# A largest eigenvalue by eleven matrix squarings and a power applied to a vector, in place of twelve squarings and a quotient of traces

### What is the reference?

```python
h = jnp.maximum(_layernorm(x, axis=-1), 0.0)
x = x + _L0_gnn_ref(h, adj, ...)
h = jnp.maximum(_layernorm(x, axis=-1), 0.0)
x = x + _L1_gnn_ref(h, adj, ...)
h = jnp.maximum(_layernorm(x, axis=-1), 0.0)
x = x + _L2_gnn_ref(h, adj, ...)
h = jnp.maximum(_layernorm(x, axis=-1), 0.0)
x = x + _L3_gnn_ref(h, adj, adj, ...)

# in _L3_gnn_ref
eig = jnp.linalg.eigvalsh(L)
lam_max = eig[-1] + 1e-08
L_norm = 2.0 * L / lam_max - jnp.eye(N, dtype=L.dtype)
xp = jnp.einsum('mn,bnf->bmf', L_norm, x)
h = xp @ Wc + bc
```

### What does the change do?

Twelve squarings and the quotient product (52 blocks) become eleven squarings (44 blocks). The eight blocks in the slots of the second pass and the trace taken at their end are gone. The same places before the LSTMs and before the third layer still take a trace, and a new one is taken inside the third layer. The last squaring stands where the quotient stood; ScalarE copies its four blocks out and sums their rows at the same time. These row sums are the vector that the power is applied to once more: TensorE multiplies it, repeated over 128 columns, by the power, so that every partition holds the resulting row. ScalarE copies the row and sums its squares, VectorE multiplies it by the rows of the adjacency and by the identity, and `lam` is the quotient of two such sums. The final product with ones now stands behind the aggregation of both graphs, where it stood behind that of the first.

```diff
-SQUARINGS = 12
+SQUARINGS = 11
...
-E_BN1, E_PASS, E_BN2, E_LN1, E_LSTM, E_LN2, E_LN3 = (0, 4), (4, 12), (12, 16), (16, 24), (24, 36), (36, 48), (48, 52)
-PASS_SLOT = 5
-NORMED = (3, 6, 9)
+E_BN1, E_BN2, E_LN1, E_LSTM, E_LN2, E_LN3 = (0, 4), (4, 8), (8, 16), (16, 28), (28, 40), (40, 44)
+NORMED = (4, 7, 9)
...
-BLOCKS_BY_ACT = [n for n in range(NT * SQUARINGS) if (n % 2 == 0 and not E_PASS[0] <= n < E_PASS[1] and not E_LSTM[0] <= n < E_LSTM[1])]
+BLOCKS_BY_ACT = [n for n in range(NT * SQUARINGS) if n >= E_LN3[0] or n % 2 == 0 and not E_LSTM[0] <= n < E_LSTM[1]]
...
+            if s == SQUARINGS - 1:
+                a.activation(eig_dst(s)[:, r, :], bank(EIG[n % 2]), ACT.Copy, accum_out=row_sums[:, r:r + 1]).then_inc(e_act, 1)
...
                 def heads():
-                    for k in range(OWN):
-                        act_norm_relu(act, LN_L3 + k, 0, k, hn[:, k])
+                    act_blocks(act, E_LN3)
+                    act_norm_relu(act, LN_L3, 0, 0, hn[:, 0])
+                    act.wait_ge(e_vec, 1)
+                    a.activation(vec_row, bank(EIG[1]), ACT.Copy).then_inc(e_row, 1)
+                    act.wait_ge(e_row, 1)
+                    a.activation(GA[:, 1, 2, :], vec_row, ACT.Square, accum_out=den).then_inc(e_den, 1)
+                    act_norm_relu(act, LN_L3 + 1, 0, 1, hn[:, 1])
...
+                def vector_applied(tiles):
+                    if tiles[0] == 0:
+                        dve.wait_ge(e_row, 1)
+                    for m in tiles:
+                        v.scalar_tensor_tensor(GA[:, 0, m, :], vec_row, 1.0, adjT[:, m, :], ALU.mult, ALU.mult, accum_out=applied[:, m:m + 1])
+                        last = v.scalar_tensor_tensor(GA[:, 1, 0, m * P:(m + 1) * P], vec_row[:, m * P:(m + 1) * P], 1.0, ident, ALU.mult, ALU.mult,
+                                                      accum_out=eig_vec[:, m:m + 1])
+                    if tiles[-1] == NT - 1:
+                        step(last)
+                        v.scalar_tensor_tensor(GA[:, 1, 1, 0:NT], applied, 1.0, eig_vec, ALU.mult, ALU.mult, accum_out=num).then_inc(nd_ok, 1)
...
                 def laplacian():
                     own_moments(LN_L3, 1)
+                    dve.wait_ge(e_act, act_kept(E_LN3[1]))
+                    v.tensor_copy(start_vec[:], row_sums).then_inc(e_start, 1)
                     rows_split(2, 0)
-                    dve_blocks(dve, (E_LN3[0] + 2, E_LN3[1]))
-                    quotient_sums()
+                    vector_applied((0, 1))
                     rows_split(2, 1)
+                    vector_applied((2, 3))
...
                     for k in range(OWN):
                         t.matmul(bank(3 * k + 1), w("L2_w2_loop"), h1F[:, k, :], start=True, stop=False)
+                        if k == 0:
+                            pe_norm(pe, NORMED[2])
                         pe_block(pe, n + 4 + k)
...
                 def heads():
+                    pe.wait_ge(e_start, 1)
+                    for m in range(NT):
+                        last = t.matmul(bank(EIG[1]), start_vec[:, m:m + 1].to_broadcast([P, P]), eig_src(SQUARINGS)[:, m, :], start=m == 0, stop=m == NT - 1)
+                    last.then_inc(e_vec, 1)
                     for k in range(OWN):
                         over_nodes_split(bank(4 * k), hnH[:, k], hnL[:, k], stop=False, pe=pe, parts=2 * (2 * OWN + k))
-                        if k == 0:
-                            pe.wait_ge(nd_ok, 1)
-                            t.matmul(bank(7)[:, 0:2], ones[:], num_den, start=True, stop=True).then_inc(nd_ps, 1)
+                    pe.wait_ge(nd_ok, 1)
+                    t.matmul(bank(EIG[0])[:, 0:1], ones[:], num, start=True, stop=True).then_inc(nd_ps, 1)
```

More of the change, by code:

```diff
@@ L147, in build @@
         lamI = sb("lamI", [P, P])
+        start_vec = sb("start_vec", [P, NT], F32R)
         Dg = sb("Dg", [P, NT, P])
@@ L154, in build @@
         aggS = sb("aggS", [P, 2, NODES])
-        rowsum, colsum, deg, dinv, rabs, any_, num_parts, den_parts, trace_parts = (tiny[:, NT * i:NT * i + NT] for i in range(9))
+        rowsum, colsum, deg, dinv, rabs, any_, applied, eig_vec, trace_parts = (tiny[:, NT * i:NT * i + NT] for i in range(9))
         rmax, shift, rshift, trace, inv_trace, norm_scale, lam = (tiny[:, 9 * NT + i:9 * NT + i + 1] for i in range(7))
-        num_den = tiny[:, 9 * NT + 8:9 * NT + 10]
+        den, num = (tiny[:, 9 * NT + 7 + i:9 * NT + 8 + i] for i in range(2))
+        row_sums = tiny[:, 9 * NT + 9:9 * NT + 9 + NT]
         NB = adjN
@@ L192, in build @@
             XW = sb("XW", [P, OWN, NODES], where=late)
+        vec_row = GA[:, 1, 3, :]
         vT = sb("vT", [P, OWN, NT, D])
@@ L264, in build @@
             sem(n) for n in ("rabs_ok", "rmax_ok", "rmaxT_ok", "c11_ok", "shift_ps", "rshift_ok", "pa_scaled", "pa_ok"))
-        e_done, e_act, e_dve, e_trace, e_sum, e_total, e_scale = (
-            sem(f"eig_{n}") for n in ("done", "act", "dve", "trace", "sum", "total", "scale"))
+        e_done, e_act, e_dve, e_trace, e_sum, e_total, e_scale, e_start, e_vec, e_row, e_den = (
+            sem(f"eig_{n}") for n in ("done", "act", "dve", "trace", "sum", "total", "scale", "start", "vec", "row", "den"))
         stacked = [[sem(f"stacked{k}_{pair}") for pair in range(HEADS // 2)] for k in range(OWN)]
@@ L434, in act_block @@
             act.wait_ge(e_done, n + 1)
-            a.activation(eig_dst(s)[:, r, :], bank(EIG[n % 2]), ACT.Copy, scale=norm_scale if s in NORMED else 1.0).then_inc(e_act, 1)
+            if s == SQUARINGS - 1:
+                a.activation(eig_dst(s)[:, r, :], bank(EIG[n % 2]), ACT.Copy, accum_out=row_sums[:, r:r + 1]).then_inc(e_act, 1)
+            else:
+                a.activation(eig_dst(s)[:, r, :], bank(EIG[n % 2]), ACT.Copy, scale=norm_scale if s in NORMED else 1.0).then_inc(e_act, 1)
         def act_blocks(act, blocks):
@@ L462, in dve_block @@
             dve.wait_ge(e_done, n + 1)
-            if s == SQUARINGS:
-                quotient(r)
-            elif s in NORMED:
+            if s in NORMED:
                 v.tensor_scalar(eig_dst(s)[:, r, :], bank(EIG[n % 2]), norm_scale, None, ALU.mult).then_inc(e_dve, 1)
@@ L481, in probs_kept @@
                 eng.wait_ge(at_pd, by_dve)
[L483 to L487, removed]
         with nc.Block() as block:
@@ L971, in second_pass @@
                     for i in range(GRAPHS):
-                        if i == GRAPHS - 1:
-                            dve_scale(dve, NORMED[0])
                         dve.wait_ge(y_ok, i + 1)
@@ L978, in second_pass @@
                             rank1_factors(i // 2 - 4)
[L979 to L983, removed]
                     dve.wait_ge(bn2_stats, GRAPHS)
@@ L1020, in layer1 @@
                         dve_block(dve, E_LN1[0] + NT + 2 * k + 1)
-                    dve_trace(dve, NORMED[1])
-                    dve_scale(dve, NORMED[1])
+                    dve_trace(dve, NORMED[0])
+                    dve_scale(dve, NORMED[0])
                 def cell_state(k, n):
@@ L1060, in lstm @@
                         cell_state(1, n)
-                    dve_trace(dve, NORMED[2])
+                    dve_trace(dve, NORMED[1])
                     hidden(1, len(CELLS) - 1)
@@ L1067, in lstm @@
                         if k == 0:
-                            dve_scale(dve, NORMED[2])
+                            dve_scale(dve, NORMED[1])
                     dve_block(dve, E_LN2[0] + 1)
[L1071 to L1074, removed]
+                def vector_applied(tiles):
[8 more added lines that the diff above has]
+                        v.scalar_tensor_tensor(GA[:, 1, 1, 0:NT], applied, 1.0, eig_vec, ALU.mult, ALU.mult, accum_out=num).then_inc(nd_ok, 1)
                 def layer2():
@@ L1086, in layer2 @@
                         dve_block(dve, E_LN2[0] + NT + 3 + 2 * k)
+                        if k == 0:
+                            dve_trace(dve, NORMED[2])
+                            dve_scale(dve, NORMED[2])
                     dve_block(dve, E_LN2[0] + 2 * NT + 3)
@@ L1093, in layer2 @@
                             own_moments(LN_L3, 0)
-                            dve_blocks(dve, (E_LN3[0], E_LN3[0] + 2))
                 def laplacian():
                     own_moments(LN_L3, 1)
+                    dve.wait_ge(e_act, act_kept(E_LN3[1]))
+                    v.tensor_copy(start_vec[:], row_sums).then_inc(e_start, 1)
                     rows_split(2, 0)
-                    dve_blocks(dve, (E_LN3[0] + 2, E_LN3[1]))
-                    quotient_sums()
+                    vector_applied((0, 1))
                     rows_split(2, 1)
+                    vector_applied((2, 3))
                     dve.wait_ge(nd_ps, 1)
-                    step(v.reciprocal(lam, bank(7)[:, 1:2]))
-                    step(v.tensor_tensor(lam, lam, bank(7)[:, 0:1], ALU.mult))
+                    dve.wait_ge(e_den, 1)
+                    step(v.reciprocal(lam, den))
```

(10 more changed lines are left out.)

### What did one profiled run look like?

The page is one execution under the profiler, slowest core; times in us unless marked ns, Lnnn a source line. Parts: engine busy times, 40 slices in busy tenths (PEclk is TensorE's granted clock), DMA queues, the critical chain, the costliest instruction groups (busy, mean ns, idle before and its releaser), DMA issues.

```text
span 365.1 us, 4947 instructions; the slowest of 8 cores (361.6 to 365.1 us)
## 1 busy us (share of the span) xinstructions
PE 320.3 (88%) x1639; PEld 228.5 (63%) x1639; DVE 227.0 (62%) x758; ACT 190.2 (52%) x413; POOL 87.1 (24%) x128
## 2 busy tenths in 40 slices
PE   1789999999889998799988999799998879888882
PEld 1756666666434545586476979666766755666752
DVE  1886888744778766812154374790248585899766
ACT  3166667664387552424535455454223146989750
POOL 0655676542000000200000010020011160055542
PEclk9999999999999999899999999989999987999997
DMA  7999000000000000000000000000000035500001
GB/s 180 292 324 333 19 0 1 3 0 0 0 2 1 0 0 1 2 0 0 2 0 0 3 0 0 2 1 0 2 1 0 2 84 133 131 0 2 3 3 57
DMA packets 4681, 14.43 MB, mean 40 GB/s; under 512 B 816, under 2 KB 1456, under 8 KB 4272
## 3 DMA queue, kind: packets, MB, share of 16 engines
q1 hardware_dynamic: 4656, 14.12, 13.4%
HBM read 10.45 MB, written 0.52 MB: 30 GB/s over the span
## 4 chain that ended last, share of the span: by engine, by line
PE 71%; DVE 16%; issue 4%; ACT 3%; POOL 3%; DMA 2%; SPq 0%; DVEq 0%; ACTq 0%; POOLq 0%
PE PS L412 9%; PE PS L1287 8%; PE PS L1363 7%; PE PS L1304 7%; PE PS L348 6%; PE PS L350 6%; PE PS L349 6%; PE PS L364 3%; PE PS L1376 3%; DVE ST L304 3%; DMA X<-in_x 2%; PE PS L1519 2%; PE PS L356 2%; POOL RSTD L318 2%; PE PS L1470 2%
## 5 line engine op out<-in xcount | busy, mean ns | idle before, releaser
L412 PE MATMUL PS<-powers 128*128 128x512 f32 x208 | 66.0, 445 | 8.1 <-DVE powers L468 3.3
L318 POOL TENSOR_TENSOR RSTD<-VE,MHALF 128x4 f32<-128x4 f32 (+2 forms) x26 | 28.3, 1087 | 113.3 <-DVE NMEAN L313 113.3
L412 PEld LDWEIGHTS PS<-powers 128*128 128x128 f32 x208 | 38.5, 193 | 26.4 <-issue 9.7
L348 PE MATMUL PS<-mats,hnL 128*128 128x512 f32 x88 | 41.9, 477 | 3.1 <-DVE hnL L1011 1.5
L617 ACT ACTIVATE GA<-PS,GB 128x128 f32<-128x128 f32 (+3 forms) x72 | 27.4, 425 | 29.0 <-PE PS L1376 16.6
L349 PE MATMUL PS<-mats,hnH 128*128 128x512 f32 x88 | 35.5, 404 | 0.0
L350 PE MATMUL PS<-mats,hnH 128*128 128x512 f32 x88 | 35.5, 403 | 0.0
L337 ACT ACTIVATE hn<-XR,NBIAS,RSTD 128x128 f32<-128x128 f32 x56 | 22.9, 484 | 21.2 <-POOL NBIAS L327 21.2
L927 DVE BATCH_NORM_STATS2 bst<-H 128x6 f32<-128x512 f32 x32 | 20.6, 685 | 19.4 <-ACT H L573 19.4
L468 DVE CAST powers<-PS 128x512 fp32r<-128x512 f32 x26 | 17.9, 687 | 21.1 <-PE PS L412 21.0
L1287 PE MATMUL PS<-aggS,W 128*128 128x512 f32 x64 | 30.0, 594 | 0.0
(11 more groups left out here) (237 smaller groups left out, 604.6 us busy)
## 6 DMA issues: line engine op xcount, KB each, us to landing
XR<-in_x SPq DMA_DIRECT2D x7, 512.0 KB, 14.8
W<-in_blocks SPq DMA_DIRECT2D x1, 3008.0 KB, 28.1
powers<-qk SPq DMA_DIRECT2D x12, 128.0 KB, 2.3
mats<-qk SPq DMA_DIRECT2D x12, 128.0 KB, 2.3
adjT<-in_adjT SPq DMA_DIRECT2D x1, 1024.0 KB, 6.7
adjN<-in_adjN SPq DMA_DIRECT2D x1, 1024.0 KB, 13.5
ROW<-in_rows SPq DMA_DIRECT2D x1, 704.0 KB, 19.0
X<-in_x SPq DMA_DIRECT2D x1, 512.0 KB, 8.9
```

The source lines that it names most:

```text
L318: g.tensor_tensor(ln_of(RSTD, j), ln_of(VE, j), MHALF[:, 0:LN_TILES[j]], ALU.pow).then_inc(ln_rstd, 1)
L348: t.matmul(ps, low[:, m, :], matH[:, m, :], start=start and m == 0, stop=False)
L412: last = t.matmul(bank(EIG[n % 2]), eig_src(s)[:, m, r * P:(r + 1) * P], eig_src(s)[:, m, :], start=m == 0, stop=m == NT - 1)
```

### What were the times without the change?

| | before |
|---|---|
| median of 3 runs | 366.55 us (366.3 to 367.22) |
| profiled execution, its own time | 366.87 us |
| its span, slowest core | 365.1 us |
| TensorE matmul busy | 320.3 us (88%), 1639 products |
| VectorE busy | 227.0 us (62%) |
| ScalarE busy | 190.2 us (52%) |
| GpSimd busy | 87.1 us (24%) |
| share of the chain that ended last | TensorE 71%, VectorE 16%, issue 4%, ScalarE 3%, GpSimd 3%, DMA 2% |
| squaring products (line 412) | 208, 66.0 us busy |

### What did the forecast say?

The prediction took TensorE's end-to-end products to bound the second pass. From 366.55 us it took 8.3 us off and added 1.3 and 1.0 us: 360.5 us, with 358.6 to 362.8 us for 8 times in 10.

### Faster or slower?

The kernel now needs 1.6% less time.

The changed kernel takes 360.8 us (median of 4 runs, 360.08 to 362.05) where the kernel before takes 366.61 us: a ratio of 0.9843, with a 95% interval of 0.9813 to 0.9873. The profiled execution took 360.68 us, and its slowest core, core 6, has a span of 358.9 us (before: 365.1 us, on core 2).

The account below looks back on a forecast made before the run.

Parts of the forecast that it names:

- The main term: Second pass: without eight blocks of a squaring and the trace at its end, the pass ends 8.3 us earlier.
- The blocks' two terms: Second pass: eight blocks of 0.91 us gone gain 7.3 us; ten later slots at ScalarE's pace lose 0.5 us.
- the trace's: End of the second pass: removing the matrix trace saves TensorE 1.09 us of idle time and 0.39 us of product.
- the bound here: Second pass: TensorE's products lie end to end and set the time; VectorE keeps up, losing eight copies.
- The new trace: Inside the third layer: TensorE waits for block 35's copy and four diagonal products, giving back 1.3 us.
- The longer head of the fourth layer: Before the fourth layer: the chain to lamI gets longer, so its use comes 1.0 us later.
- the 8 us by which the prediction let them run bare at worst: Fourth layer's head, strongest way to a slower end: vector's chain runs with no aggregation beneath, total 367.6 us; slower given 0.02.
- The two places of give-back: New trace inside the third layer, 1.3 us, and lamI's later use in the fourth layer, 1.0 us.

### Why was the prediction right?

The forecast was 360.5 us; the kernel takes 360.8 us, and took 360.51 us when it was timed a second time. The main term held in size and mechanism; that the total came within 0.3 us is in part luck, as the smaller terms show.

*The main cause.* The time fell by 5.8 us (366.61 to 360.8 us). The kernel got faster because eight blocks of a squaring, and the matrix trace behind them, no longer stand between the 16 slots (one graph each) of the second pass, where TensorE's products are the chain. The 16 slots took 36.2 to 36.4 us and now take 28.2 us on every core. With the eight blocks alone removed from the kernel before, the slots took 29.6 us and the kernel 358.85 us; with the trace removed as well, 28.2 us and 358.01 us. So the blocks are 6.8 us (0.85 us each) and the trace 1.4 us, 8.2 us together; the prediction had 8.3 us: 7.3 us for the blocks, less 0.5 us because a slot without a block goes by ScalarE's normalization (1.77 us) and not by the products alone (1.72 us), and 1.5 us for the trace's idle time and product. The blocks' two terms together (6.8 us) and the trace's held. The slots without blocks took 1.79 us on the chain, and TensorE's weight loads waited for ScalarE's normalized halves in all 16 of them, as in six before the change, which bears out that ScalarE sets their pace.

The Trainium skill, in "TensorE: Matmul & The Clock Gate" (Part 1, "Wait — 56ns, not 53.3ns?"), gives 215.7 ns from one 512-column product to the next at 2.4 GHz; four of them, as an estimate from it, are 0.86 us. The measured 0.91 us of a block on the chain is 0.05 us more; the 0.85 us that each removed block gained is lower because the slots left behind run slower.

*It is not VectorE.* VectorE's copy of each block (0.69 us) lies in the same slots. With these copies cut to a sixteenth and the products kept, the kernel took 366.47 us, a ratio of 1.0013 (0.9995 to 1.003), and the slots were as long as before. The prediction had TensorE as the bound here, and that holds.

*The new trace.* The prediction took 1.3 us for the matrix trace now taken inside the third layer, from the old trace's idle time and product. The stretch that holds it, from the third layer's loop product to lamI's use, was 26.5 us with it and 25.5 us without it: 1.0 us, 0.3 us less, because the diagonals are nearer to done when TensorE comes to the product (it idles 0.38 us for them, not 1.09 us).

The Trainium skill says in "Perfetto Trace Analysis" ("Optimization Strategies") to speed up the engine that blocks the critical path when TensorE idles for it. The places where a matrix trace is taken agree: TensorE idled 1.09 us for the old one and still 0.94 us when the blocks and VectorE's copies of them were gone, because VectorE's program has the diagonals behind other work (in the latter two operations of 0.59 and 0.73 us).

*The longer head of the fourth layer.* The prediction had `lamI` (the identity scaled by the eigenvalue, for the fourth layer's last products) come late and its use 1.0 us later; the stretch grew by 0.7 us: 25.5 us in the changed kernel without its new trace, 24.8 us with the quotient. The row's copy, its squares and VectorE's four steps lie under the aggregation, and the 8 us by which the prediction let them run bare at worst did not come; what is bare behind it is the product with ones and the tiny operations up to `lamI`, for which TensorE waits 0.95 us. That wait is near the forecast, but it is not the whole account. TensorE also waits 0.98 us for the vector, while 0.83 and 1.55 us of waits in the kernel before are gone or nearly so: over the stretch it idled 2.5 us before and 2.15 us without the new trace. What lengthened the stretch are the vector's own products: TensorE was busy for 23.4 us in place of 22.4 us. The prediction counted neither these products, nor the wait for the vector, nor the waits that went; about 2.0 us against 2.3 us, they nearly cancel, which is luck.

*What the sum left out.* The two places of give-back were set at 2.3 us and took 1.7 us in their stretch, so the sum should have come out 0.5 us better than forecast; yet the time is 0.3 us worse. Without the new trace the changed kernel takes 358.08 us, and 358.05 us when it was timed beside the changed kernel's 360.51 us: 2.7 and 2.5 us less, of which the stretch explains 1.0 us. One VectorE operation in the attention, on the last scores of a core's first graph, starts 0.36 us later in the changed kernel, on all 16 of its profiled cores, and the granted clock falls to 0.50 for a time (a dip) in the head of the attention on all 16, where 5 of 16 without the trace are spared. From lamI's use to the end a spared core takes 79.1 us, one with a short dip 80.8 us (81.1 us in the changed kernel) and one with a dip of about twice that length 82.3 us (82.7 us). The time is that of the slowest of eight cores. In both profiled executions of the changed kernel that core had the longer dip, in both without the new trace the shorter one, which together with the late operation is 1.9 us. Against this the stretch between the pass and the third layer's loop product got 0.4 us shorter (117.3 to 116.9 us on cores of the same clock). These terms were not in the prediction; they nearly cancel against its overestimate of the give-back, which is luck. The late operation shows in the changed kernel and in none of the profiles without the new trace; by what way the one brings the other is not shown. For the dip the case is weaker: the mean granted clock of all cores over the timed runs is 0.982 in both timings of the changed kernel and 0.985 and 0.986 in those without the new trace, but the number of spared cores varies much from kernel to kernel, and the cause stays open.

### What carries over to other kernels?

Filling work costs nothing only where its engine waits: here blocks in slots whose products lay end to end on TensorE cost 0.85 us each. A reduction whose result comes back to TensorE costs the wait as well as the product (1.09 us and 0.39 us for the old matrix trace), so look at where the other engine's program has the work that feeds it. Split a change's effect by stretches between the same instructions on all cores: here two stretches agreed within 0.2 us on all eight, while spans from core to core differed by some 4 us, with the clock and with the time at which the pass began.

### What was not expected of the hardware?

The same program, the kernel before, took three lengths from lamI's use to the end, 78.9, 80.7 to 81.2 and 82.0 us, on the eight cores of one execution, by whether and for how long the granted clock stood at 0.50 behind TensorE's waits in the head of the attention. The Trainium skill ("TensorE: Matmul & The Clock Gate", Part 1, "What's actually happening") says that the monitor behind this clock sets one of two levels, and that its phase is not tied to the kernel's start. In the profiles the granted clock is 1.00 or 0.50 wherever it was recorded, and the fall comes on some cores and not on others, as that would have it; no run here shows the phase itself. And one operation of VectorE was 0.36 us late at the same place of the program on all 16 profiled cores of the changed kernel, with nothing in the profile that it waited for.
